# Attention scores from head-packed rows in scratch memory, on 32-partition tiles

## The edit

Q and k parts are stored, in stage a, to scratch memory in the order that the products want: for each head 32 rows, four slots of 8. Stage a waits for all 64 stores. In stage b two loads of 256 KB bring a group's packs, the maxima go over one row of each head (after the queries have landed), and each score product reads only its head's 32 partitions. The masked copies `k_own`, on GpSimd (heads 0, 1) and ScalarE (heads 2, 3), are gone. A wait `c_half` keeps the two heads that share a bank of `c_ps` apart.

```diff
@@ stage a
-            nc.gpsimd.memset(keep["q_pack"][:].bitcast(F32), 0.0)
-            nc.gpsimd.memset(keep["k_pack"][:], 0.0).then_inc(zeroed, 1)
+            nc.gpsimd.memset(unit_rows[:], 0.0).then_inc(zeroed, 1)
+            nc.gpsimd.tensor_scalar(unit_rows[:], unit_rows[:], first_row[:], None, ALU.add).then_inc(unit_rows_done, 1)
...
+            def store(packs, b, slot, rows):
+                place = packs[128 * G * b:128 * G * (b + 1), :].rearrange("(h s d) n -> h s d n", s=SLOTS_K, d=DK)
+                sp.dma_start(place[:, slot, :, :], rows).then_inc(packed, 16)
+
+            for b in range(NB):
+                cols = slice(b * L, (b + 1) * L)
+                sp.wait_ge(hi_done, 2 * b + 2)
+                store(io["q_packs"], b, 0, q_hi[:, cols])
+                store(io["q_packs"], b, 1, q_hi[:, cols])
+                store(io["k_packs"], b, 0, k_hi[:, cols])
+                store(io["k_packs"], b, 2, k_hi[:, cols])
+                sp.wait_ge(lo_done, b + 1)
+                store(io["q_packs"], b, 2, q_lo[:, cols])
+                store(io["q_packs"], b, 3, q_lo[:, cols])
+                store(io["k_packs"], b, 1, k_lo[:, cols])
+                if b == 0:
+                    sp.wait_ge(unit_rows_done, 1)
+                store(io["k_packs"], b, 3, unit_rows[:])
+            sp.wait_ge(packed, 16 * 8 * NB)
@@ stage b, SyncE
-                for slot, piece in ((1, k_hi), (2, k_lo), (3, k_hi)):
-                    sp.dma_start(k_pack[S_ROW * slot:S_ROW * (slot + 1), par, :], piece[src, cols]).then_inc(k_in[par], 16)
-                for slot, piece in ((1, q_hi), (2, q_hi), (3, q_lo)):
-                    sp.dma_start(q_pack[S_ROW * slot:S_ROW * (slot + 1), par, :].bitcast(F32), piece[src, cols])\
-                        .then_inc(q_in[par], 16)
+                sp.dma_start(k_pack[:, par, :].bitcast(F32), io["k_packs"][rows, :]).then_inc(k_in[par], 16)
+                sp.dma_start(q_pack[:, par, :].bitcast(F32), io["q_packs"][rows, :]).then_inc(q_in[par], 16)
...
+            def load_max(b, g):
+                sp.wait_ge(q_in[g % 2], uses(b, g) * 32 - 16)
+                sp.dma_start(q_pack[MAX_ROW:128:S_ROW, g % 2, :].bitcast(F32), neg_max[:, g % 2, :]).then_inc(q_in[g % 2], 16)
@@ stage b, TensorE
-                    last = nc.tensor.matmul(ab_ps[:, at:at + n], k_own[:, par, j, kt * 128:(kt + 1) * 128],
-                                            q_pack[:, par, L - n:L], start=True, stop=True)
+                    last = nc.tensor.matmul(ab_ps[:, at:at + n], k_pack[head, par, kt * 128:(kt + 1) * 128],
+                                            q_pack[head, par, L - n:L], start=True, stop=True)
...
+                if j % 2:
+                    pe.wait_ge(c_half, pair + 1)
-                last = nc.tensor.matmul(c_ps[:, 256 * (j % 2):256 * (j % 2) + 256], k_own[:, par, j, 256:384],
-                                        q_pack[:, par, 256:512], start=True, stop=True)
+                last = nc.tensor.matmul(c_ps[:, 256 * (j % 2):256 * (j % 2) + 256], k_pack[head, par, 256:384],
+                                        q_pack[head, par, 256:512], start=True, stop=True)
@@ stage b, ScalarE and GpSimd
-                    nc.scalar.activation(k_own[:, g % 2, j, :], k_pack[:, g % 2, :], ACT.Copy,
-                                         scale=head_mask[:, j:j + 1]).then_inc(own_act, 1)
...
-                    nc.gpsimd.tensor_tensor(k_own[:, g % 2, j, :], k_pack[:, g % 2, :],
-                                            head_mask[:, j:j + 1].broadcast_to([128, L]), ALU.mult).then_inc(own_pool, 1)
```

More of the change, by code:

```diff
@@ L33 @@
 S_ROW = HG * DK
+SLOTS_K = S_ROW // DK
+MAX_ROW = (SLOTS_K - 1) * DK
 CONSTS, CONST_COLS = {}, 0
@@ L93, in qkv_phase @@
         set_in, zeroed = sem("set_in"), sem("zeroed")
-        one_rows = sb("one_rows", [128, 1])
+        first_row, unit_rows = sb("first_row", [128, 1]), sb("unit_rows", [128, L])
+        first_row_done, unit_rows_done, packed = sem("first_row_done"), sem("unit_rows_done"), sem("packed")
         block = ctx.enter_context(nc.Block())
@@ L101, in _ @@
             pool.dma_start(keep["head_mask"][:], io["head_mask"]).then_inc(set_in, 16)
-            pool.dma_start(one_rows[:], io["one_rows"]).then_inc(set_in, 16)
             nc.gpsimd.memset(keep["q_own"][:].bitcast(F32), 0.0)
-            nc.gpsimd.memset(keep["q_pack"][:].bitcast(F32), 0.0)
             for part, value in ((slice(0, DK), 0.0), (slice(DK, 2 * DK), 1.0), (slice(2 * DK, 32), 0.0)):
                 nc.gpsimd.memset(v_aug[:, :, :, :, part].rearrange("p a t j d -> p (a t j) d"), value)
-            nc.gpsimd.memset(keep["k_pack"][:], 0.0).then_inc(zeroed, 1)
-            pool.wait_ge(set_in, 32)
+            nc.gpsimd.memset(unit_rows[:], 0.0).then_inc(zeroed, 1)
             pool.wait_ge(zeroed, 1)
-            nc.gpsimd.tensor_scalar(keep["k_pack"][:].rearrange("p a n -> p (a n)"),
-                                    keep["k_pack"][:].rearrange("p a n -> p (a n)"), one_rows[:], None, ALU.add)
+            pool.wait_ge(first_row_done, 1)
+            nc.gpsimd.tensor_scalar(unit_rows[:], unit_rows[:], first_row[:], None, ALU.add).then_inc(unit_rows_done, 1)
             with pool.Fori(0, NB) as b:
@@ L114, in _ @@
                 nc.gpsimd.tensor_copy(q_bf[:, bass.ds(b * L, L)], q_hi[:, bass.ds(b * L, L)])
+            pool.wait_ge(set_in, 16)
         @block.sync
@@ L229, in _ @@
             dve.wait_ge(w_in, 48)
+            nc.vector.reduce_sum(first_row[:], ident[:, 0:128:DK], AX.X).then_inc(first_row_done, 1)
             inverse_root(1)
@@ L312, in attention_phase @@
         pb = lambda n, w: ctx.enter_context(nc.psum_tensor("b_" + n, [128, w], F32))
-        q_hi, q_lo, k_hi, k_lo = (keep[n] for n in ("q_hi", "q_lo", "k_hi", "k_lo"))
         q_bf, k_bf, v_all, ident = keep["q_bf"], keep["k_bf"], keep["v_all"], keep["ident"]
@@ L317, in attention_phase @@
         den_in, den_done, recip_out = sem("den_in"), sem("den_done"), sem("recip_out")
-        k_own = sb("k_own", [128, 2, HG, L], F32R)
         probs = sb("probs", [128, 2, 2, PAIR])
@@ L333, in attention_phase @@
         max_T_done, neg_done = sem("max_T_done"), sem("neg_done")
-        own_pool, own_act = sem("own_pool"), sem("own_act")
+        c_half = sem("c_half")
         ab_done, c_done, exp_ab, exp_c = sem("ab_done"), sem("c_done"), sem("exp_ab"), sem("exp_c")
@@ L380, in _, with load @@
             sp.dma_start(above_f[:], io["above"]).then_inc(const_in, 16)
-            def load(b, g):
-                par, src, cols = g % 2, slice(S_ROW * g, S_ROW * (g + 1)), bass.ds(b * L, L)
-                for slot, piece in ((1, k_hi), (2, k_lo), (3, k_hi)):
-                    sp.dma_start(k_pack[S_ROW * slot:S_ROW * (slot + 1), par, :], piece[src, cols]).then_inc(k_in[par], 16)
-                for slot, piece in ((1, q_hi), (2, q_hi), (3, q_lo)):
-                    sp.dma_start(q_pack[S_ROW * slot:S_ROW * (slot + 1), par, :].bitcast(F32), piece[src, cols])\
-                        .then_inc(q_in[par], 16)
-            def load_max(g):
-                sp.dma_start(q_pack[0:S_ROW:DK, g % 2, :].bitcast(F32), neg_max[:, g % 2, :]).then_inc(q_in[g % 2], 16)
+            def load(b, g, u):
+                par, rows = g % 2, bass.ds(u * 128, 128)
+                sp.dma_start(k_pack[:, par, :].bitcast(F32), io["k_packs"][rows, :]).then_inc(k_in[par], 16)
[3 more added lines that the diff above has]
+                sp.dma_start(q_pack[MAX_ROW:128:S_ROW, g % 2, :].bitcast(F32), neg_max[:, g % 2, :]).then_inc(q_in[g % 2], 16)
             def send_sums(b, g, u):
                 sp.dma_start(sums[bass.ds(u * 128, 128), :], out_T[:, g % 2, :]).then_inc(sums_out[g % 2], 16)
-            load(0, 0)
+            load(0, 0, 0)
             sp.wait_ge(neg_done, 1)
-            load_max(0)
+            load_max(0, 0)
             def slot(b, g, u):
@@ L404, in slot @@
                         sp.wait_ge(c_done, u * 2)
-                    load(*where(b, g, 1))
+                    load(*where(b, g, 1), u + 1)
                     sp.wait_ge(neg_done, u + 2)
-                    load_max((g + 1) % G)
+                    load_max(*where(b, g, 1))
                 if not first(u, 1):
@@ L497, in scores @@
             def scores(b, g, u, j):
-                par, pair = g % 2, u * 2 + j // 2
+                par, pair, head = g % 2, u * 2 + j // 2, slice(S_ROW * j, S_ROW * (j + 1))
                 if j == 0:
[L501 to L504, removed]
+                    pe.wait_ge(k_in[par], uses(b, g) * 16)
+                    pe.wait_ge(q_in[par], uses(b, g) * 32)
                 if not (first(u, 1) and j < 2):
@@ L513, in scores @@
                     pe.wait_ge(exp_c, pair)
-                last = nc.tensor.matmul(c_ps[:, 256 * (j % 2):256 * (j % 2) + 256], k_own[:, par, j, 256:384],
-                                        q_pack[:, par, 256:512], start=True, stop=True)
                 if j % 2:
```

(21 more changed lines are left out.)

## The computation

```python
x = L0_attn_x                                   # (8, 512, 128)
h = _layernorm(x) * (1 + ca) + sa
qkv = h @ W_qkv + b_qkv                         # 16 heads of 8 columns
q, k, v = split(qkv)
scores = einsum('bhqd,bhkd->bhqk', q, k) / sqrt(8)
scores = where(tril, scores, -inf)
attn = softmax(scores)
out = einsum('bhqk,bhkd->bhqd', attn, v)
x = x + ga * (out @ W_out + b_out)
h = _layernorm(x) * (1 + cb) + sb
# then: two of 8 experts per row, chosen by h @ gate_w.T, each silu(h@w1.T) * (h@w3.T) @ w2.T
x = x + gb * moe(h)
```

## Baseline

| what | before |
|---|---|
| median of 3 runs | 770.46 us (769.4 to 773.23) |
| the profiled execution | 772.35 us, span 770.6 us |
| TensorE busy, whole span | 612.9 us (80%) |
| VectorE, ScalarE, GpSimd busy, whole span | 573.2, 426.2, 404.0 us |
| in 200 to 300 us: TensorE, VectorE, ScalarE, GpSimd busy | 96.13, 83.88, 74.03, 54.82 us |
| TensorE weight loads busy in 200 to 300 us | 57.96 us |
| granted clock in 200 to 300 us | 1.00 |
| DMA share and rate in 200 to 300 us | 0.23, 66 GB/s |

### Profiler output for the unedited kernel

How to read it: one execution, slowest core, us unless ns; L and a number is a source line. 1 busy time by engine, 2 the same in 40 slices (tenths; PEclk the granted TensorE clock), 3 DMA queues, 4 the chain that set the end, 5 groups by cost and what they waited for, 6 DMA issues and landing times. The chain is left out here.

```text
span 770.6 us, 15723 instructions
## 1 busy us (share of the span) xinstructions
PE 612.9 (80%) x4488; PEld 444.1 (58%) x4489; DVE 573.2 (74%) x1283; ACT 426.2 (55%) x765; POOL 404.0 (52%) x592
## 2 busy tenths in 40 slices
PE   3778899999999999999965444048999999999910
PEld 2444555555555555555554433037888888888810
DVE  5967888888888888888517997984666666666687
ACT  2653677777777777777821233124555555555532
POOL 5120455555555555555627544356666666666435
PEclk9985999999999999999987555578999999999965
DMA  5010122222222222222278910001111111111165
GB/s 144 0 26 21 46 67 66 69 69 63 62 69 69 69 69 69 69 68 71 60 196 220 329 57 30 0 0 42 49 46 46 44 44 46 46 45 46 34 180 158
DMA packets 50886, 55.94 MB, mean 73 GB/s; under 512 B 7456, under 2 KB 32544, under 8 KB 50848
## 3 DMA queue, kind: packets, MB, share of 16 engines
q1 hardware_dynamic: 45168, 44.91, 20.6%
q0 software_dynamic: 4672, 9.45, 4.5%
q10 hardware_dynamic: 1008, 1.11, 0.6%
HBM read 25.04 MB, written 17.56 MB: 55 GB/s over the span
## 5 line engine op out<-in xcount | busy, mean ns | idle before, releaser
L450 DVE TENSOR_REDUCE b_row_max<-b_max_ps 128x1 f32<-128x512 f32 (+2 forms) x384 | 175.1, 508 | 48.9 <-PE b_max_ps L486 43.6
L642 POOL TENSOR_SCALAR_AFFINE_SELECT b_probs<-b_probs 128x256 f32<-128x256 f32 (+1 forms) x320 | 109.2, 369 | 160.3 <-ACT b_probs L596 160.0
L596 ACT ACTIVATE b_probs<-b_ab_ps 128x1024 f32<-128x1024 f32 x128 | 128.8, 1020 | 27.4 <-PE b_ab_ps L509 27.3
L484 PE MATMUL b_max_ps<-k_bf,q_own 128*128 (+4 forms) x512 | 127.6, 315 | 9.6 <-DVE b_above L457 4.3
L484 PEld LDWEIGHTS b_max_ps<-k_bf,q_own 128*128 128x128 bf16 x512 | 50.4, 98 | 91.3 <-DVE b_row_max L450 52.2
L1220 POOL DMA_INDIRECT y_rows<-d_y,dst x72 | 70.9, 985 | 55.5 <-DVE d_y L1387 55.5
L486 PE MATMUL b_max_ps<-b_above,b_ident_bf 128*128 128x128 bf16 x512 | 97.2, 226 | 0.0
L509 PE MATMUL b_ab_ps<-q_pack,b_k_own 128*128 128x512 f32 (+2 forms) x384 | 92.8, 350 | 1.0 <-POOL b_k_own L636 0.4
L1373 DVE TENSOR_TENSOR d_g<-d_silu,d_ps 128x512 f32<-128x512 f32 x72 | 49.5, 688 | 53.7 <-ACT d_silu L1321 36.9
L531 PE MATMUL b_o_ps<-b_probs,v_aug 128*32 128x512 f32 (+3 forms) x1024 | 87.6, 441 | 2.4 <-POOL b_probs L642 2.4
L1214 POOL DMA_INDIRECT d_h<-h_rows,src x72 | 69.7, 969 | 31.7 <-issue 21.5
(11 more groups left out here) (200 smaller groups left out, 1255.9 us busy)
## 6 DMA issues: line engine op xcount, KB each, us to landing
sums<-out_T SPq DMA_DIRECT2D x32, 256.0 KB, 2.0
k_pack<-k_hi SPq DMA_DIRECT2D x64, 64.0 KB, 2.0
q_pack<-q_hi SPq DMA_DIRECT2D x64, 64.0 KB
w_lo<-in_w_T SPq DMA_DIRECT2D x4, 1024.0 KB, 8.9
d_y_both<-y_rows SPq DMA_DIRECT2D x8, 512.0 KB, 7.2
a_x<-in_x SPq DMA_DIRECT2D x4, 512.0 KB, 8.2
k_pack<-k_lo SPq DMA_DIRECT2D x32, 64.0 KB, 1.9
q_pack<-q_lo SPq DMA_DIRECT2D x32, 64.0 KB
```

Source lines behind the costliest of these rows:

```text
L450: last = nc.vector.reduce_max(row_max[:, par, i, j:j + 1], bank[:, c:c + 128 * (i + 1)], AX.X)
L484: nc.tensor.matmul(bank[:, c:c + 128 * (i + 1)], q_own[:, gv, j, i * 128:(i + 1) * 128], k_bf[:, bass.ds(bv * L, 128 * (i + 1))], start=Tr ...
L596: nc.scalar.activation(probs[:, par, pair, 1024 * j:1024 * (j + 1)], ab_ps[:, 1024 * j:1024 * (j + 1)], ACT.Exp, scale=scale).then_inc(exp ...
L642: nc.gpsimd.affine_select(out=p, in_=p, pattern=pattern, compare_op=ALU.is_ge, fill=0.0, base=0, channel_multiplier=-1).then_inc(masked, 1)
```

## Measured

Run time went up by 14.4%.

The changed kernel took 881.2 us (878.85 to 885.63, 4 runs) against 770.46 us: slower by a factor of 1.144, 95% interval 1.138 to 1.149. The profiled execution has a span of 876.7 us.

A forecast was written before the change was run, and what follows sets the result against it. The prediction took TensorE to set the pace in the attention stage, with the stores holding the stage before it. It summed 770.5 + 31 for stores - 9 for freed ScalarE time = 792.5 us, and said 794, range 780 to 818.

The forecast's parts named there:

- The products stream the same columns, so no shorter stream.: Attention stage: score products stream the same columns from 32 partitions instead of 128, so no shorter stream; counted as no change.
- Neighbours are fills or transposes over all partitions, so no overlap.: Attention stage: the score products' neighbours in the order use all partitions, so heads do not overlap; no gain counted.
- The stores hold the first stage: 58.5 us from 20.9 us, so the attention stage starts 31 us later.: Before the attention stage: 64 stores, 16.8 MB at 287 GB/s, end about 79.5 us; adds 31 us.
- ScalarE's free time gives back 9 us.: Attention stage: removed copies shorten the c products' weight-load wait for exponentials and perhaps small gaps; 6 to 12 us, taken as 9.
- The larger loads are counted as nothing.: Attention stage: two loads per group, 512 KB instead of 392 KB, still have most of a 10 us group to land; nothing added.
- The strongest way to the other side: narrow products overlap and get cheaper.: Attention stage: cheaper or overlapping 32-partition products save 48 us against 31, giving about 753 us; faster by over 0.5%: chance 0.09.
- The 8.4 us for VectorE: Attention stage: VectorE's time per group, to which a group would fall if narrow products got cheaper or overlapped; 1.5 us saved each.

## Review

### Why the prediction was wrong

The prediction gave 794 us (780 to 818) and the kernel took 881.2 us. The direction was right, and the largest cost was missed: the products over 32 partitions stood in the sum at nothing. **The main cause of the loss is the 32-partition score products, above all that TensorE's granted clock falls with them.** With the change as it is but the products over all 128 partitions, the kernel took 797.85 us: 83.3 of the 110 us that were lost are gone with this alone. Over 64 partitions it took 823.53 us. So the loss, against the 771.48 us that the kernel before took beside these runs, splits into about 26 us for the stores of the first stage, 26 us for products that are narrow at all, and 58 us for going from 64 to 32 partitions. The prediction had 31 us for the stores, a gain of 9 us from the copies, and nothing for the other two.

- **"The products stream the same columns, so no shorter stream."** From this the prediction took the products' cost as unchanged, and this step failed. The columns are the same, but not the clock: in the changed kernel it is 0.80 to 0.83 in the middle of the attention stage against 1.00, in spells of some 7 us at 0.50 (1.2 GHz), though TensorE is busy 99.39 of 100 us. A group took 12.18 us instead of 9.65. The clock fell in two of every three groups, and these took 13.3 to 13.8 us; those between them, with the same products at a clock of 1.00, took 10.2 to 10.6 us. Over 64 partitions the clock was 1.00 and a group took 10.29 us. The page TensorE: Matmul & The Clock Gate of the Trainium skill (Part 1: The HAM clock gate) says that the clock is set by how busy TensorE has been lately. The busy time in this trace does not follow that: it was 2.00 of 2.00 us while the clock stood at 0.50, and with products over 128 partitions the clock was 1.00 at 94.73 of 100 us. In these runs the outcome changed with the number of partitions of the score products, and with the number of heads that were narrow.

- **"Neighbours are fills or transposes over all partitions, so no overlap."** No overlap was seen, but the cost of a change between narrow and wide products was left out. With the clock at 1.00 throughout the middle of the stage, four heads over 64 partitions added 0.60 us to a group, and two heads over 32, with the other two over 128, added 0.30 us: 0.15 us per head. With the wide products kept and one small narrow product of 16 columns put ahead of each head's, the clock stayed at 1.00 and the kernel took 824.73 us, 26.9 more than without the small products. That includes the small products and their weight loads; so changes of shape cost time, and as many of them do not by themselves lower the clock in the middle of the stage. The page TensorEngine Tiling (Array Packing) of the Trainium skill (Key Properties) states that a change of tiling mode drains TensorE; the timeline fits this, with 0.14 us instead of 0.02 between the starts of the last wide and the first narrow product, and 0.26 instead of 0.17 on the way back. The 26 us between 128 and 64 partitions are this (31 times 0.60 is 18.6 us) and a slower start: the first sums were stored at 120.7 us instead of 113.0, and the clock was 0.50 from 90 to 110 us instead of 0.81.

- **"The stores hold the first stage: 58.5 us from 20.9 us, so the attention stage starts 31 us later."** The mechanism was right, the rate too low. It was taken as 287 GB/s from the packets of the attention stage, and from 30 to 60 us the stores ran at 349 GB/s. The stage started 21 us later in the changed kernel (70.8 us against 49.8), 23.5 us later with the stores alone added to the kernel before (73.3 us). That kernel took 797.03 us, 25.3 more than the 771.77 us of the kernel before beside it.

- **"ScalarE's free time gives back 9 us."** It gave nothing. The kernel with stores alone, copies kept, took 797.03 us, and the one without copies and with wide products 797.85. The c products' wait for ScalarE's exponentials, from which the gain was read, was 3.5 us per 100 in both. ScalarE's timeline of the kernel before shows why (start, duration, and in brackets the idle time before):

```profile
245.89 1.00 ACT L596 ACTIVATE b_probs<-b_ab_ps 128x1024 f32<-128x1024 f32 x1
246.79 0.59 ACT L601 ACTIVATE b_probs<-b_c_ps 128x512 f32<-128x512 f32 x1
247.27 1.33 ACT L579 ACTIVATE b_k_own<-k_pack,head_mask 128x512 fp32r<-128x512 f32 x2
250.48 0.60 ACT L607 ACTIVATE out_T<-b_o_ps 128x512 f32<-128x512 f32 x1 [1.88 <-PE b_o_ps L531]
```

The copies stood behind the last exponential of a run and ahead of 1.88 us of idle time. With the copies gone and the products wide, that wait grew to 3.11 us, and TensorE gave the next scores no earlier: ScalarE still waited 0.5 us for them after the copy of `out_T`.

- **"The larger loads are counted as nothing."** That held: with them and wide products a group took 9.69 us, against 9.65 before.

- **"The strongest way to the other side: narrow products overlap and get cheaper."** Nothing of it was seen. (The 8.4 us for VectorE were worked from a group of 10 us; a group took 9.65 us, so they are 8.1.) A narrow weight load took as long as a wide one: for the c products 183 ns in the median over 32 partitions, against 188 with the products over 128 and all else the same. The page TensorE: Matmul & The Clock Gate of the Trainium skill (LDWEIGHTS) says that this time goes by columns and not by partitions, and the trace agrees.

Two things stay open. Why the clock falls with narrow products is not settled by these runs: they show that 64 partitions in all heads, or 32 in two of four, keep it full in the middle of this stage, and 32 in all four do not, though even then every third group passes at 1.00. And in the experiments over more partitions the scores differ in value, since heads are summed; the kernel before, and the one with stores alone added, whose copies hold zeros in three quarters of the rows, had the true scores and a clock of 1.00. So over 128 partitions it is not the summed values that keep the clock up; for 64 partitions, and for two narrow heads of four, that was not tried.

### What to carry to other kernels

A product over 32 partitions instead of 128 is no saving by itself when its columns stay the same: here it streamed and loaded in the same time at the same clock, paid some 0.15 us for each head's narrow products between wide ones, and with all four heads of a group narrow TensorE lost its full clock for part of the time (58 us of 881). Rows of zeros in a wide product cost nothing beside that: the kernel before, with three quarters of its rows zero, took 9.65 us for a group. Whether narrow products pay where several run side by side, no run here shows. Look at the granted clock before and after. Time freed on an engine counts only where its work stood ahead of something that was waited for: look at what comes right after the work that is taken away.

### What the runs showed that was not expected

- TensorE's clock fell to 0.50 with TensorE busy 2.00 of 2.00 us, in two of every three groups for most of the stage, with nothing but the number of partitions of the score products different from a kernel whose clock stayed at 1.00. A group with a fall took 13.3 to 13.8 us, one without 10.2 to 10.6.
- After the idle time between the stages, the narrow products also kept the clock low for longer: from 90 to 110 us it was 0.81 over 128 partitions, 0.75 with a small narrow product ahead of each head's wide ones, 0.66 with two of four heads narrow, and 0.50 over 64 or 32.
- Stores of 256 KB in rows of 2 KB from 128 partitions to scratch memory ran at 349 GB/s from 30 to 60 us, from one queue.
